# A decoder layer in fp32 on one core: a warm-up of two wide products, and batch 0's output projection by tiles

## The diff under test

The warm-up has two products of 512 columns in place of eight of 128, and the zeros are four times as wide. Half of one key and value projection moves ahead of the transposes of x1. In batch 1, the second half of a unit's scores waits for its banks after the first product of the first half, not before it. Batch 0's output projection is two jobs, one for each tile of 128 tokens, in units 1 and 2 of batch 1's loop, and the moments, sum and second norm that follow go by tiles. The last weighing of batch 0 moves from the first unit of batch 1 to the last of batch 0. The scaling of the down weights moves to steps 5 and 6 of batch 0's loop, the split of batch 1's second queries to step 15 of it, and the head normalising of batch 0 to step 0 of batch 1's loop. The norm's gain is multiplied by the residual scale once, on GpSimd.

```diff
 V_TILES = {(0, 0): (0,), (0, 1): (1,), (0, 2): (2, 3), (1, 0): (0, 1), (1, 1): (2,), (1, 2): (3,)}
-WARM_UP = 8
+WARM_UP = 2
 
...
 HL_PAIRS = ((0, 0), (0, 1), (1, 0))
+SCORE_PAIRS = ((0, 0), (1, 0), (0, 1))
 
...
                 5: [(("q", 1, 0), 4), (("v", 1, 2), 6)], 6: [(("q", 1, 1), 5)]}.get(w, [])
-    return {1: [(("delta", 0), 7)], 6: [(("x2t", 0), 2)]}.get(w, [])
+    return {1: [(("delta", 0, 0), 7)], 2: [(("delta", 0, 1), 7)], 6: [(("x2t", 0), 2)]}.get(w, [])
 
...
 
+    if u in (UNITS - 1, UNITS):
+        return [2 * u - 1, 2 * u, 2 * u + 1] if u < UNITS else [2 * u]
     return [n for n in (2 * u - 1, 2 * u) if n >= 0]
...
         (("zt_first", 1, 1), [6]), (("kv", 0, 0), [2]), (("kv", 0, 1), [3]), (("aq", 0), [4]), (("k", 0, 0), [1]), (("k", 0, 1), [3]),
-        (("a", 0), [7]), (("zt", 1, 0), [5]), (("zt", 1, 1), [6]), (("y", 0), [0]), (("kv", 1, 0), [2]), (("v", 0, 0), [7]), (("v", 0, 1), [4]), (("x1t", 0), [6]), (("kv", 1, 1), [0]),
+        (("a", 0), [7]), (("zt", 1, 0), [5]), (("zt", 1, 1), [6]), (("y", 0), [0]), (("kv", 1, 0), [2]), (("v", 0, 0), [7]), (("v", 0, 1), [4]), (("kv", 1, 1), [0]), (("x1t", 0), [6]),
         (("q", 0, 0), [5]), (("aq", 1), [7]),
...
         rstd = sb("rstd", [P, B, TT])
-        rstd_rs = sb("rstd_rs", [P, B, TT])
         z = sb("z", [P, B * TT, D])
...
         silu = sb("silu", [P, 2, 2, S])
-        warm = kv_prod[:, 0, 0, 0:P]
+        warm = kv_prod[:, 0].rearrange("p t d -> p (t d)")
         delta = turned[:].rearrange("p t a r -> p t (a r)")
...
         hidden_high_ready, hidden_low_ready = sem("hidden_high_ready"), sem("hidden_low_ready")
-        stats_taken = sem("stats_taken")
+        lg_ready = sem("lg_ready")
         last_stats, last_mean = sem("last_stats"), sem("last_mean")
...
                 nc.gpsimd.dma_start(hl[1][:], raw, accum_op=ALU.add).then_inc(ready, 16)
+            def scale_gain():
+                pool.wait_ge(loaded["late_row"], 16)
+                pool.wait_ge(res_ready, 2)
+                nc.gpsimd.tensor_tensor(row[:, R_LG:R_LG + D], row[:, R_LG:R_LG + D],
+                                        res2[:, 0:1].to_broadcast([P, D]), ALU.mult).then_inc(lg_ready, 1)
             def x1_shifted(b):
...
             low(gate_hl, gate_sb[:], gate_low_ready)
+            scale_gain()
             inverse_root(1)
...
             x1_shifted(1)
-            pool.wait_ge(res_ready, 2)
-            def after_cross(b):
+            def inverse_root_of(b, t):
                 uses[0] += 1
                 pool.wait_ge(var_ready, uses[0])
-                link(nc.gpsimd.tensor_tensor(rstd[:, b, :], var_eps[:, b, :], power[:, 0:TT], ALU.pow))
-                ins = nc.gpsimd.tensor_tensor(rstd_rs[:, b, :], rstd[:, b, :], res2[:, 0:1].to_broadcast([P, TT]),
-                                              ALU.mult)
-                ins.then_inc(rstd_ready, 1)
-            after_cross(0)
-            inverse_root(0)
+                nc.gpsimd.tensor_tensor(rstd[:, b, t:t + 1], var_eps[:, b, t:t + 1], power[:, 0:1],
+                                        ALU.pow).then_inc(rstd_ready, 1)
+            for t in range(TT):
+                for _ in ("cross", "second"):
+                    inverse_root_of(0, t)
             pool.wait_ge(down_negated, FC // DOWN_RUN)
             low(down_hl, down_sb[:], down_low_ready)
-            after_cross(1)
+            inverse_root(1)
             inverse_root(1)
...
                         down_negative(0)
+                    if b == 1 and s == 7:
                         down_weights(1)
...
                 dve.wait_ge(dve_step, steps[0])
-            roots, root_of = [0], [0] * B
+            roots, root_of, root_of_tile = [0], [0] * B, [0] * TT
             def moments(b, src, scale=1.0):
...
                 if b > 0:
-                    dve.wait_ge(*filled("delta", b - 1))
+                    dve.wait_ge(*filled("delta", b - 1, TT - 1))
                 nc.vector.transpose(ctx_out_t[:, c, :],
...
                 moments(b, lambda t: ps[:, bank("delta", b), D * t:D * (t + 1)], scale=res2[:, 1:2])
+            def cross_moments(t):
+                dve.wait_ge(*filled("delta", 0, t))
+                link(nc.vector.bn_stats(stats[:, 0, t, :], ps[:, bank("delta", 0, t), D * t:D * (t + 1)]))
+                link(nc.vector.bn_aggr(mean_var[:, 0, t, :], stats[:, 0, t, :]))
+                nc.vector.tensor_scalar(var_eps[:, 0, t:t + 1], mean_var[:, 0, t, 1:2], res2[:, 1:2], EPS,
+                                        ALU.mult, ALU.add).then_inc(var_ready, 1)
+                roots[0] += 1
+                root_of_tile[t] = roots[0]
+            def cross_centre(t):
+                dve.wait_ge(lg_ready, 1)
+                nc.vector.scalar_tensor_tensor(out=delta[:, t, :], in0=ps[:, bank("delta", 0, t), D * t:D * (t + 1)],
+                                               scalar=mean_var[:, 0, t, 0:1], in1=row[:, R_LG:R_LG + D],
+                                               op0=ALU.subtract, op1=ALU.mult).then_inc(*take("delta", 0, t))
+            def cross_sum(t):
+                dve.wait_ge(*taken("delta", 0, t))
+                dve.wait_ge(rstd_ready, root_of_tile[t])
+                dve.wait_ge(x1b_ready[0], 16)
+                link(nc.vector.scalar_tensor_tensor(out=delta[:, t, :], in0=delta[:, t, :], scalar=rstd[:, 0, t:t + 1],
+                                                    in1=x1b[:, t], op0=ALU.mult, op1=ALU.add))
+            def second_moments(t):
+                link(nc.vector.bn_stats(stats[:, 0, t, :], delta[:, t, :]))
+                link(nc.vector.bn_aggr(mean_var[:, 0, t, :], stats[:, 0, t, :]))
+                nc.vector.tensor_scalar(var_eps[:, 0, t:t + 1], mean_var[:, 0, t, 1:2], 1.0, EPS,
+                                        ALU.mult, ALU.add).then_inc(var_ready, 1)
+                roots[0] += 1
+                root_of_tile[t] = roots[0]
+            def second_normalise(t):
+                dve.wait_ge(rstd_ready, root_of_tile[t])
+                nc.vector.tensor_scalar(x2[:, t, :], delta[:, t, :], mean_var[:, 0, t, 0:1], rstd[:, 0, t:t + 1],
+                                        ALU.subtract, ALU.mult).then_inc(x2_ready[0], 1)
             def delta_centre(b):
+                dve.wait_ge(lg_ready, 1)
                 for t in range(TT):
...
                     last = nc.vector.scalar_tensor_tensor(out=delta[:, t, :], in0=delta[:, t, :],
-                                                          scalar=rstd_rs[:, b, t:t + 1], in1=x1b[:, TT * b + t],
+                                                          scalar=rstd[:, b, t:t + 1], in1=x1b[:, TT * b + t],
                                                           op0=ALU.mult, op1=ALU.add)
                 link(last)
-            def stream2_stats(b, t):
-                nc.vector.bn_stats(stats[:, b, t, :], delta[:, t, :]).then_inc(stats_taken, 1)
-            def stream2_variance(b):
-                dve.wait_ge(stats_taken, TT)
-                for t in range(TT):
-                    last = nc.vector.bn_aggr(mean_var[:, b, t, :], stats[:, b, t, :])
-                link(last)
-                nc.vector.tensor_scalar(var_eps[:, b, :], mean_var[:, b, :, 1], 1.0, EPS,
-                                        ALU.mult, ALU.add).then_inc(var_ready, 1)
-                roots[0] += 1
-                root_of[b] = roots[0]
             def stream2_moments(b):
...
                         take_k_low(1, 0)
+                        scale_down(0)
                     if b == 0 and s == 6:
-                        scale_down(0)
+                        scale_down(1)
                     if b == 0 and s == 7:
...
                     if b == 0 and s == 15:
-                        scale_down(1)
-                    if b == 1 and s == 4:
                         split_q_high(1, 1)
                         split_q_low(1, 1)
-                    if b == 1 and s == 1:
+                    if b == 1 and s == 0:
                         turn_pv(0, 1)
-                    if b == 1 and s == 2:
                         normalise_heads(0, 1)
-                    if b == 1 and s == 3:
                         turn_heads(0, 1)
                     if b == 1 and s == 5:
-                        delta_moments(0)
+                        cross_moments(0)
+                        cross_centre(0)
                     if b == 1 and s == 6:
-                        delta_centre(0)
+                        cross_sum(0)
+                        second_moments(0)
                     if b == 1 and s == 7:
-                        stream2_sum(0)
+                        cross_moments(1)
+                        cross_centre(1)
                     if b == 1 and s == 8:
-                        stream2_stats(0, 0)
+                        cross_sum(1)
                     if b == 1 and s == 9:
-                        stream2_stats(0, 1)
-                        stream2_variance(0)
-                    if b == 1 and 10 <= s < 10 + TT:
```

(68 more changed lines are left out.)

## What the kernel has to compute

```python
x = layernorm(x + attn(x))      # linear attention: Y = (A * Q) @ W_out + b_out, + X
x = layernorm(x + xattn(x))     # 16 heads of 16 features over 512 context tokens, below
x = layernorm(x + ffn(x))       # silu(x @ gate.T * gate_s) * (x @ up.T * up_s) @ down.T * down_s, 704 wide

# xattn
scores = clip(q @ k.T / 4, -50, 50); scores = clip(where(attend, scores, -10000), -50, 50)
probs = softmax(scores)
delta = min(max(residual_scale, 0), 0.3) * ((probs @ v) @ Wo.T + bo)
delta = (delta - mean) / sqrt(var + 1e-5) * ln_gamma + ln_beta
```

## Where the time went without the edit

| | before |
|---|---|
| median of 3 runs | 112.42 us (112.38 to 113.03) |
| the profiled execution's own time | 112.46 us |
| its span in the trace | 110.7 us |
| TensorE busy | 102.3 us, 92% |
| VectorE busy | 87.6 us, 79% |
| ScalarE busy | 74.7 us, 67% |
| GpSimd busy | 26.1 us, 24% |
| mean granted TensorE clock | 0.994 |

### Profiler output for the unedited kernel

One profiled execution on the slowest core, in us unless ns is written; L12 is line 12 of the kernel. 1 busy time (PEld: TensorE's weight loads), 2 busy tenths in 40 slices (PEclk: granted clock), 3 DMA queues, 4 the chain that ended last, 5 costly groups with the idle time before them and its releaser, 6 DMA issues. The chain is left out here.

```text
span 110.7 us, 2264 instructions
## 1 busy us (share of the span) xinstructions
PE 102.3 (92%) x842; PEld 71.0 (64%) x842; DVE 87.6 (79%) x217; ACT 74.7 (67%) x112; POOL 26.1 (24%) x41
## 2 busy tenths in 40 slices
PE   6999999999999999999988998999999999999930
PEld 6846567657656665767535553533789998999820
DVE  0736995898888859889899999979979897637572
ACT  3223988968688978889879979999742352444620
POOL 7204942856252000650000003030111130200000
PEclk9999999999999999999999999999999999999997
DMA  3999999999809900089000000000077000020002
GB/s 81 280 280 334 315 418 402 302 327 232 213 7 201 178 3 6 0 157 174 6 0 0 0 6 0 0 0 6 0 145 142 6 0 0 0 95 0 6 0 95
DMA packets 8058, 12.22 MB, mean 110 GB/s; under 512 B 880, under 2 KB 5360, under 8 KB 8048
## 3 DMA queue, kind: packets, MB, share of 16 engines
q1 hardware_dynamic: 6336, 8.13, 22.4%
q0 software_dynamic: 1280, 3.80, 18.2%
q10 hardware_dynamic: 432, 0.15, 0.5%
HBM read 7.75 MB, written 0.52 MB: 75 GB/s over the span
## 5 line engine op out<-in xcount | busy, mean ns | idle before, releaser
L525 ACT ACTIVATE weights<-ps,mask_bias 128x1024 f32<-128x1024 f32 x32 | 33.9, 1112 | 6.0 <-PE ps L1155 5.4
L840 DVE TENSOR_SCALAR weights<-weights 128x1024 f32<-128x1024 f32 x32 | 21.6, 684 | 3.5 <-ACT weights L525 3.4
L1168 PE MATMUL ps<-weights,v_sb 128*32 128x256 f32 x256 | 17.8, 386 | 0.3 <-DVE weights L840 0.3
L1168 PEld LDWEIGHTS ps<-weights,v_sb 128*32 128x32 f32 x256 | 6.3, 108 | 9.8 <-DVE weights L840 3.9
L331 POOL TENSOR_TENSOR rstd<-var_eps,power 128x2 f32<-128x2 f32 x6 | 5.3, 886 | 24.1 <-DVE var_eps L603 19.5
L1155 PE MATMUL ps<-q_high,k_high 32*128 32x512 f32 x64 | 8.1, 490 | 1.5 <-ACT weights L525 0.9
L486 ACT ACTIVATE hidden_high<-silu 128x512 fp32r<-128x512 f32 x6 | 3.8, 632 | 8.3 <-DVE silu L913 6.0
L565 ACT ACTIVATE silu<-ps,col 128x256 f32<-128x256 f32 (+1 forms) x12 | 5.0, 466 | 5.8 <-PE ps L1020 5.8
L1060 PE MATMUL ps<-w_in_sb,z_t 128*128 128x512 f32 x16 | 7.9, 624 | 0.0
L1155 PEld LDWEIGHTS ps<-q_high,k_high 32*128 32x128 f32 x64 | 3.3, 181 | 7.1 <-issue 6.8
L1020 PE MATMUL ps<-x_high,gate_high 128*128 128x256 f32 x24 | 7.1, 294 | 0.2 <-issue 0.2
(11 more groups left out here) (169 smaller groups left out, 258.2 us busy)
## 6 DMA issues: line engine op xcount, KB each, us to landing
ctx_sb<-ctx_t SPq DMA_DIRECT2D x2, 512.0 KB, 7.3
w_in_sb<-w_in SPq DMA_DIRECT2D x3, 256.0 KB, 3.4
gate_sb<-gate_t SPq DMA_DIRECT2D x1, 768.0 KB, 10.7
down_sb<-down_t SPq DMA_DIRECT2D x1, 768.0 KB, 18.2
gate_low<-gate_sb POOLq DMA_DIRECT2D x1, 768.0 KB, 7.0
down_low<-down_sb POOLq DMA_DIRECT2D x1, 768.0 KB, 5.8
row<-rows SPq DMA_DIRECT2D x1, 640.0 KB, 9.3
up_sb<-up_t SPq DMA_DIRECT2D x1, 640.0 KB, 13.0
```

What stands on the lines that cost most here:

```text
L525: nc.scalar.activation(weights[:, (e - 1) % NE], ps[:, k0:k0 + 2, :].rearrange("p a (h s) -> p (a h) s", h=2), ACT.Exp, scale=SCORE_SCALE, ...
L840: nc.vector.tensor_scalar(w, w, E_HIGH, E_LOW, ALU.min, ALU.max).then_inc(clipped, 1)
L1168: last = nc.tensor.matmul(ps[32 * j:32 * (j + 1), bank("pv", b, c), S * half:S * (half + 1)], v_sb[:, b * KT + kt, (2 * c + half) * HG + j ...
```

## A guess before measuring

The prediction took ScalarE's exponentials to bound batch 1's loop and summed 112.42 - 0.25 - 0.45 = 111.7 us, between 110.8 and 112.8 us in 8 of 10 cases; faster by over 1% 0.34, within 1% 0.56, slower by over 1% 0.10.

## Measured

The kernel now needs 0.71% more time.

The changed kernel took 113.32 us (median of 22 runs, 112.81 to 114.70) against 112.46 us (median of 22 runs, 111.90 to 113.76): a ratio of 1.0071, with a 95% interval of 1.0052 to 1.0089. It is slower by 0.7%, where 111.7 us was forecast. Ratios here are taken over the runs that no slower state disturbed, so they can differ a little from the quotient of two medians. The profiled execution of it took 113.31 us, with a span of 111.5 us against 110.7.

The account below looks back on a forecast made before the run.

Parts of the forecast that it names:

- a gain of 0.45 us: Batch 1's loop: net gain subtracted in the forecast sum, beside 0.25 us for another place; the text counts 0.5 us kept.
- Most of the 0.68 us of waiting behind the output projection should go: Batch 1's loop: with the projection in halves, each beside one ScalarE job, most of ScalarE's 0.68 us wait at 65.72 goes.
- The third weighing and the head normalising give part of it back: Batch 0's last unit: third weighing ahead of next scores, whole-head normalising in one VectorE step; 0.5 us kept, not 0.9.
- Of these parts 0.5 us is kept, not 0.9: Batch 1's loop: gain left after part of the wait comes back, counted as 0.5 us instead of 0.9.
- The slower case: Batch 0's loop: down-weight scaling, 1.26 us of VectorE per half, makes clipping late, TensorE and ScalarE wait: 113.3 us.
- The query comes up to 0.3 us earlier: Projections ahead of the loops: half a key/value projection fills TensorE's 0.3 us wait; queries and first scores up to 0.3 earlier.
- The warm-up moves the transposes by 0.1 us at most: Opening: four 512-column records stream as many columns as sixteen of 128, so transposes start as before, within 0.1 us.
- Shifted scores are worth 0.1 to 0.2 us: Batch 1: shifted scores let only one product in six run ahead, worth 0.1 to 0.2 us.
- The feed-forward stage is unchanged: Feed-forward stage after the loops: the stage itself was expected to stay as it was, no gain or loss.

## Afterwards

### Why the prediction was wrong

The kernel was forecast to take 111.7 us, 0.6% less; it took 113.32 us, 0.7% more, with a ratio of 1.0071 (1.0052 to 1.0089).

**The main cause is the second sum and norm of batch 0 by tiles: it makes the clips of batch 1's steps 8 to 10 late.** In the changed kernel VectorE took 6.34 us from the clip of step 6 to that of step 10, and 5.39 us in the kernel before. It was tested in a variant with the output projection whole and the boundary between the batches as before. There the stretch from batch 1's first exponentials to the copy of the transposed stream took 20.41 us, and 19.60 us once each step of the norm took both tiles together again. The ratio to the kernel before went from 1.0072 to 0.9939 (112.05 us and 0.9950 in a second such kernel, with 19.59 us); of the 1.3 us between the two traces, 0.38 us was an earlier start of the loops, which the norm does not explain. The changed kernel lost 0.61 us in this stretch; most of the rest, 0.33 us, is the pace of the feed-forward stage, which is told below.

Two things make these clips late. First, the work is dearer by tiles. VectorE has almost as many instructions as before (219 against 217), but those of the two tiles no longer stand back to back: the statistics of one tile took 0.42 us and of both 0.75, the aggregation 0.18 and 0.25, the variance of one column 0.21 and of two 0.23. Between the clips of steps 5 to 12 the side work took about 5.6 us against 5.0 by the starts of neighbouring instructions, without the waits. Behind the clip of step 8 another 0.2 us went by until GpSimd's inverse root of the second tile was there.

Second, part of the work stands elsewhere: the moments of the second tile, about 0.8 us, come behind the clip of step 7, where both tiles' moments stood in step 5 before, for about 0.4 us of centring that moved the other way. From the clip of step 6 to that of step 12 VectorE took 7.87 us by tiles and 7.91 us joined: there the joined steps have 0.59 us of waiting for an inverse root and one normalising more, but behind the clip of step 10.

TensorE weighs only what is clipped, and the next scores stand behind the weighing; so with the norm alone differing, the clips of steps 5 and 8 lay 5.72 us apart in place of 5.01, TensorE's wait ahead of one weighing went from 0.30 to 1.01 us, and ScalarE waited 1.11 us for the next scores. The same steps spread further along the loop were not run, so the two parts are not priced apart.

In the changed kernel itself the norm is not alone. TensorE, with half of the projection in each of two units, had no idle time from 61.86 to 73.38 us, and ScalarE began step 8 of the loop 0.91 us later than before, ahead of most of the norm's delay. But with the projection whole again the loop took longer, not less, as long as the norm went by tiles. The halves with the norm joined were not run: how much of the 0.61 us either would cost alone stays open.

The Trainium skill says on its page "VectorE: DVE Perf Modes", in the section on the trn2 errata, that an operation that reads SBUF pays a fixed extra cost per instruction and that many small tiles pay it each time. The variance agrees: one instruction took 0.21 us for one column and 0.23 us for two. The aggregation shows that a neighbour hides much of an instruction's cost: two back to back took 0.25 us, not twice the 0.18 us of one by itself.

**The step that failed** is the prediction's reading of batch 1's loop. It took ScalarE as the bound, weighed the halves of the projection against ScalarE's copies, counted a gain of 0.45 us, and gave the moments, sums and norms by tiles no term at all. Measured, the loop lost 0.61 us, 0.35 us net of the 0.26 us won between the batches. The steps one by one:

- *Most of the 0.68 us of waiting behind the output projection should go.* It did not. ScalarE waited 0.94 us behind the first half and 0.41 us behind the second: each half takes TensorE 1.37 us with its own bias product, on top of about 2 us of scores and weighing, while ScalarE has two exponentials and one copy, 2.9 us. Putting the projection in one piece and the two copies together, with the rest of the change kept, did not help: the time rose to 114.28 us (1.0161), as VectorE then stood 1.02 us for the whole projection.
- *The third weighing and the head normalising give part of it back.* They do delay the loop: two waits of TensorE for clips, 0.26 and 0.42 us, stand at its start. With the projection whole, having them in place took the loop from 20.41 to 21.52 us. With the halves it is hidden: once weighing, head normalising and the second query's split were put back, TensorE stood 1.11 us for the bank of the first half instead, and the kernel took 112.90 us (1.0062).
- *Of these parts 0.5 us is kept, not 0.9.* The sum takes 0.45 us for it, a small slip; nothing of it was kept in the loop itself.
- *The slower case: down scaling in the middle of batch 0's loop makes clips late, for 113.3 us.* The measured time is that figure, but by luck. From the first exponential to the last pair of batch 0 the kernel took 25.00 us before and 24.99 us after. VectorE had room there: its 1.25 us of waiting for an exponential, ahead of step 6, took up the first scaling.
- *The query comes up to 0.3 us earlier.* TensorE's wait for x1 went, and its query product started 0.2 us earlier, at 24.48 in place of 24.68; the first exponential did not, at 28.80 against 28.70. TensorE stood 0.45 us for the context's load earlier on. On ScalarE the copy of x1 came 0.57 us later, with squares and a gate copy behind it, so that the query was read at 25.76 us as at 25.75 before. With warm-up and order as before the ratio was 1.007 (1.0045 to 1.0095) as in the changed kernel, so this term was nothing where 0.25 us was counted.
- *The warm-up moves the transposes by 0.1 us at most.* That held: 4.87 against 4.94 us.
- *Shifted scores are worth 0.1 to 0.2 us.* Between the last exponentials of batch 0 and the first of batch 1 the change gained 0.26 us, also where the boundary was as before. The shifted scores are the likely reason, as the first product waits for one exponential less; they were not run alone.
- *The feed-forward stage is unchanged.* Its code is, its time is not: 27.52 us against 27.19. With one unused buffer of 32 bytes that moves the later ones back, the stage took 27.21 us and the changed kernel 112.99 us (1.0015, 0.9993 to 1.0037); part of that ratio is an earlier start, which differs between kernels with the same opening. No row of the profile before could show this.

The stages add up: +0.10 before the first exponential, -0.26 between the batches, +0.61 in batch 1's loop, +0.07 behind it and +0.33 us in the feed-forward stage give 0.85 us, and the spans differ by 0.8 us. The runs don't part the 0.61 us further.

### What to carry to other kernels

Before a step is cut into tiles, price it by the engine that runs it. Instructions of two tiles that stood back to back, and hid part of each other's time, then stand alone, and some of the work moves to another place in the loop. Ask what else that engine must deliver in between: here it is the clip, for which TensorE and, behind it, ScalarE wait. VectorE was busy for 79% of the span before, but for 5.31 of the 6 us from 69 to 75, 89%; in the changed kernel it was 5.70 us, 95%. The share that counts is the one of that stretch. And where two engines are near the bound, undoing one part of a change can gain nothing or cost more: here putting the projection in one piece took the loop from 20.46 to 21.52 us, though with the boundary put back as well it took 20.41 us. Then, a kernel that drops or adds a buffer has moved all later ones; where one stage with the same code changes its pace, put the addresses back before looking for a reason in the change.

### What the runs showed of the hardware

- The pace of fp32r products of 256 columns depended on where the buffers lie: 0.120 us in all six kernels with the changed kernel's addresses, 0.117 to 0.118 us in the three with 32 bytes more ahead of the buffers, as in the kernel before, and 0.118 us in one with 64 bytes more. The granted clock in that stage was 1.00, the 2.4 GHz level, in the kernel before and in the changed one. Why one position costs 2% is open; the remainder by 64 bytes does not explain it, as two kernels with the same one differ.
- GpSimd's power took 0.90, 0.90 and 1.00 us for 128 x 1 values (averages of three traces), and 0.83 to 0.91 us for 128 x 2 (averages of three traces), so two tiles in two instructions cost about twice as much as in one. Single ones took from 0.57 to 1.27 us.
- With the same warm-up of two wide products, the first eight records of the key and value projection took 3.67 to 4.19 us in seven traces, and with eight narrow ones 3.67, 3.74 and 4.11 us in three. The warm-up's form doesn't order these.
